# Attention exponentials per 512-column tile instead of per pair, and related changes in a transformer layer with a mixture of experts

### What is the reference?

```python
x = x + attn(layernorm(x), w_aq, w_ak, w_av, w_ao)
x = x + ffn(layernorm(x), router_w, experts_bias, w1, w3, w2, sw1, sw3, sw2)

# attn: 8 heads of width 128, T = 2048
q, k, v = rope(x @ w_aq), rope(x @ w_ak), x @ w_av
s = einsum('bihd,bjhd->bhij', q, k) / 128
s = s - 1e30 * (i < j)                       # causal
p = softmax(s, axis=-1)
r = einsum('bihd,hdm->bim', einsum('bhij,bjhd->bihd', p, v), w_ao)

# ffn: 8 experts and 1 shared expert, hidden width 2048
logits = xf @ router_w.T + experts_bias
cw = top-2 of logits, softmax over the two, 0 for the other experts
moe = sum over e of (cw[:, e] * silu(xf @ w1[e]) * (xf @ w3[e])) @ w2[e]
out = moe + (silu(xf @ sw1) * (xf @ sw3)) @ sw2
```

### Which lines change?

In attention each tile of scores has its own exponential over 512 columns, from its own bank (4 or 5), into its own half of a pT of 1024 columns; the order of TensorE's list is tile by tile. The layernorm uses banks 0 to 3 for every slice. The rows of combine weights are bf16 and their matmul has a bf16 row of ones; the DMA writes to another part of the row. The output transposes use banks 0 and 1, go tile by tile and wait for the last sum of the experts. The staging and the router's raw weights lie elsewhere, the eight PSUM banks are eight tensors, and a smaller identity is loaded.

```diff
--- before.py
+++ after.py
@@ -155,13 +155,15 @@
     csn = nc.alloc_sbuf_tensor("csn", [128, 4096], BF16)
     s_sb = nc.alloc_sbuf_tensor("s_sb", [128, 3072], F32)
     maskm = nc.alloc_sbuf_tensor("maskm", [128, 896], BF16)
-    pT = nc.alloc_sbuf_tensor("pT", [128, 2048], BF16)
-    identb = nc.alloc_sbuf_tensor("identb", [128, 128], BF16)
+    pT = nc.alloc_sbuf_tensor("pT", [128, 1024], BF16)
+    identb = nc.alloc_sbuf_tensor("identb", [8, 16], BF16)
     identf = nc.alloc_sbuf_tensor("identf", [128, 128], F32)
     pmat_sb = nc.alloc_sbuf_tensor("pmat_sb", [128, 128], BF16)
     onesb = nc.alloc_sbuf_tensor("onesb", [128, 1], BF16)
     ones1 = nc.alloc_sbuf_tensor("ones1", [1, 128], F32)
+    ones1b = nc.alloc_sbuf_tensor("ones1b", [1, 128], BF16)
     rwT = nc.alloc_sbuf_tensor("rwT", [128, KC * 8], BF16)
+    rw_raw = nc.alloc_sbuf_tensor("rw_raw", [8, DM], BF16)
     bias_rep = nc.alloc_sbuf_tensor("bias_rep", [128, 8], F32)
     cwtok = nc.alloc_sbuf_tensor("cwtok", [128, 128], F32)
     lg_sb = nc.alloc_sbuf_tensor("lg_sb", [128, 128], F32)
@@ -183,13 +185,10 @@
     mh_sb = nc.alloc_sbuf_tensor("mh_sb", [1, 8], F32)
 
     bigf = big[:, :].bitcast(F32)
-    rw_raw = big[0:8, 16384:16384 + DM]
     csnf = csn[:, :].bitcast(F32)
     sf = s_sb
 
-    PS = nc.alloc_psum_tensor("psall", [128, 4096], F32)
-    ps = [PsBank(PS[:, i * 512:(i + 1) * 512]) for i in range(8)]
-    ps45 = PS[:, 2048:3072]
+    ps = [PsBank(nc.alloc_psum_tensor(f"ps{i}", [128, 512], F32).ap()) for i in range(8)]
 
     stack = ExitStack()
     mk = lambda name: Ch(stack.enter_context(nc.semaphore(name)))
@@ -237,7 +236,7 @@
         bank.frees.append(tok)
         return tok
 
-    t_identb = dma(ld, "sync", identb[:, :], d["c_identb"])
+    t_identb = dma(ld, "sync", identb[0:8, 0:16], d["c_identb"][0:8, 0:16])
     t_identf = dma(ld, "sync", identf[:, :], d["c_identf"])
     t_mask = dma(ld, "sync", maskm[:, :], d["c_mask"])
     t_eb = dma(ld, "sync", sf[0:1, 0:8], d["eb"].rearrange("(a b) -> a b", a=1))
@@ -253,6 +252,7 @@
     b.emit("vector", lambda e: e.memset(onesb[:, :], 1.0), incs=[(dv, 1)])
     b.emit("vector", lambda e: e.memset(zer128[:, :], 0.0), incs=[(dv, 1)])
     t_ones1 = b.emit("vector", lambda e: e.memset(ones1[:, :], 1.0), incs=[(dv, 1)])[0]
+    b.emit("vector", lambda e: e.memset(ones1b[:, :], 1.0), incs=[(dv, 1)])
 
     WQ0, WK0, WVG = 0, 2048, 4096
     wq_flat = d["wq"].rearrange("(kc p) n -> p kc n", p=128)
@@ -352,7 +352,7 @@
                               lambda e, o=xn_sb[:, col:col + 512],
                               i=x_sb[:, col:col + 512]: e.tensor_copy(o, i),
                               waits=t_x_tok, incs=[(dv, 1)])[0]
-            bank_s = ps[(ts % 2) * 2]
+            bank_s = ps[0]
             for kc in range(KC):
                 col = kc * T + tcol
                 bank_prod(bank_s,
@@ -363,7 +363,7 @@
             t_sum = bank_s.ready
             xsq = [sf[:, 2560 + i * 256: 2560 + (i + 1) * 256].bitcast(BF16)
                    for i in range(2)]
-            bank_q = ps[(ts % 2) * 2 + 1]
+            bank_q = ps[1]
             t_xsq_pe = [None, None]
             for kc in range(KC):
                 xa = xsq[kc % 2]
@@ -395,7 +395,7 @@
             t6 = b.emit("vector", lambda e: e.tensor_scalar_mul(U2, U0, -1.0),
                         waits=[t5], incs=[(dv, 1)])[0]
             t7 = b.emit("vector", lambda e: e.tensor_mul(U0, U2, U1), incs=[(dv, 1)])[0]
-            bank_a, bank_b = ps[4 + (ts % 2)], ps[6 + (ts % 2)]
+            bank_a, bank_b = ps[2], ps[3]
             bank_prod(bank_a, lambda e: e.matmul(bank_a.ap[:, :], ones1[:, :], U1,
                                                  start=True, stop=True),
                       waits=[t5, t6, t_ones1])
@@ -588,39 +588,31 @@
                           e.matmul(o, onesb[:, :], r, start=s0, stop=s1_),
                           waits=[tex_], last=s1)
 
-            for kp in range(nkt // 2):
-                for ki in range(2):
-                    kt = 2 * kp + ki
-                    sb_ = ps[4 + ki]
-                    bank_prod(sb_,
-                              lambda e, o=sb_.ap[:, :],
-                              l=ks[:, kt * 128:(kt + 1) * 128],
-                              r=qs[:, qc * 512:(qc + 1) * 512]:
-                              e.matmul(o, l, r, start=True, stop=True),
-                              waits=rope_done[h])
-                    if kt >= 4 * qc:
-                        moff = 384 - 128 * (kt - 4 * qc)
-                        tmk = bank_cons(sb_, "vector",
-                                        lambda e, o=sb_.ap[:, :],
-                                        m=maskm[:, moff:moff + 512]: e.tensor_add(o, o, m),
-                                        waits=[t_mask])
-                        sb_.ready = tmk
-                ptb2 = pT[:, (kp % 2) * 1024: (kp % 2) * 1024 + 1024]
-                w = [t_negmh, ps[4].ready, ps[5].ready] + ps[4].frees + ps[5].frees
-                tex = b.emit("scalar",
-                             lambda e, o=ptb2: e.activation(o, ps45, AF.Exp,
-                                                            bias=negmh[:, 0:1],
-                                                            scale=1.0 / DH),
-                             waits=w, incs=[(ac, 1)])[0]
-                ps[4].frees.append(tex)
-                ps[5].frees.append(tex)
-                for ki in range(2):
-                    kt = 2 * kp + ki
-                    vsl = big[:, kt * 512 + hh * 128: kt * 512 + hh * 128 + 128]
-                    ptb = pT[:, (kp % 2) * 1024 + ki * 512: (kp % 2) * 1024 + ki * 512 + 512]
-                    if pend is not None:
-                        emit_ol(pend, s1=False)
-                    pend = (tex, vsl, ptb, kt)
+            for kt in range(nkt):
+                sb_ = ps[4 + (kt % 2)]
+                bank_prod(sb_,
+                          lambda e, o=sb_.ap[:, :],
+                          l=ks[:, kt * 128:(kt + 1) * 128],
+                          r=qs[:, qc * 512:(qc + 1) * 512]:
+                          e.matmul(o, l, r, start=True, stop=True),
+                          waits=rope_done[h])
+                if kt >= 4 * qc:
+                    moff = 384 - 128 * (kt - 4 * qc)
+                    tmk = bank_cons(sb_, "vector",
+                                    lambda e, o=sb_.ap[:, :],
+                                    m=maskm[:, moff:moff + 512]: e.tensor_add(o, o, m),
+                                    waits=[t_mask])
+                    sb_.ready = tmk
+                ptb = pT[:, (kt % 2) * 512: (kt % 2) * 512 + 512]
+                tex = bank_cons(sb_, "scalar",
+                                lambda e, o=ptb, i=sb_.ap[:, :]:
+                                e.activation(o, i, AF.Exp, bias=negmh[:, 0:1],
+                                             scale=1.0 / DH),
+                                waits=[t_negmh], ch=ac)
+                vsl = big[:, kt * 512 + hh * 128: kt * 512 + hh * 128 + 128]
+                if pend is not None:
+                    emit_ol(pend, s1=False)
+                pend = (tex, vsl, ptb, kt)
             emit_ol(pend, s1=True)
             til = bank_cons(lb, "vector",
                             lambda e, o=invl_row, i=lb.ap[0:1, :]: e.reciprocal(o, i))
@@ -786,7 +778,7 @@
                   waits=[tcw])
         t_cw_rows.append(
             bank_cons(bankt, "vector",
-                      lambda e, o=csnf[0:8, tt * 128:(tt + 1) * 128], i=papt:
+                      lambda e, o=csn[0:8, tt * 128:(tt + 1) * 128], i=papt:
                       e.tensor_copy(o, i)))
 
     if dbg and "xn2" in dbg:
@@ -831,7 +823,6 @@
         w2_tok[(widx, dc)] = dma(wd_w2[par], "gpsimd", dst, src, waits=[w2_free[par]])
 
     eo_mul_tok = [None, None]
-    t_xfinal_dc = [None] * KC
     pf_w1(0, 0)
     pf_w3(0, 0)
     pf_w1(0, 1)
@@ -846,19 +837,19 @@
         nwidx = e_order[ei + 1] if ei + 1 < len(e_order) else None
         if not shared:
             if e_ == 0:
-                cwsrc = csnf[0:1, 0:2048]
+                cwsrc = csn[0:1, 0:2048]
                 tok_cwsrc = list(t_cw_rows)
             else:
-                tok_cp = dma(sw_cw, "sync", csnf[0:1, 0:2048], csnf[e_:e_ + 1, 0:2048],
+                tok_cp = dma(sw_cw, "sync", csn[0:1, 2048:4096], csn[e_:e_ + 1, 0:2048],
                              waits=[(pe, pe.n)] + t_cw_rows)
-                cwsrc = csnf[0:1, 0:2048]
+                cwsrc = csn[0:1, 2048:4096]
                 tok_cwsrc = [tok_cp]
             for tsb in range(NTS):
                 bank = ps[tsb % 2]
                 bank_prod(bank,
                           lambda e, o=bank.ap[:, :],
                           r=cwsrc[0:1, tsb * 512:(tsb + 1) * 512]:
-                          e.matmul(o, ones1[:, :], r, start=True, stop=True),
+                          e.matmul(o, ones1b[:, :], r, start=True, stop=True),
                           waits=tok_cwsrc)
```

(21 more changed lines are left out.)

### Where does the old version spend its time?

The page is one execution under the profiler, slowest core; times in us unless marked ns, Lnnn a source line. Parts: engine busy times, 40 slices in busy tenths (PEclk is TensorE's granted clock), DMA queues, the critical chain, the costliest instruction groups (busy, mean ns, idle before and its releaser), DMA issues.

```text
span 5036.0 us, 47942 instructions; the slowest of 8 cores (5025.5 to 5036.0 us)
## 1 busy us (share of the span) xinstructions
PE 4154.9 (83%) x16650; PEld 1675.2 (33%) x16650; DVE 1557.7 (31%) x2516; ACT 539.8 (11%) x773; POOL 669.9 (13%) x649
## 2 busy tenths in 40 slices
PE   5356556555656559999999999999999999999998
PEld 2121112111111224444444444444444444444443
DVE  4532332333222633223223232232232332322323
ACT  0001110111111001001011011010010110110100
POOL 0620011011100331001011011011010110110100
PEclk9575556555555769999999999999999999999997
DMA  4010000000000124334344334344333343334332
GB/s 95 0 13 0 4 5 0 4 5 4 0 0 6 12 21 40 37 36 40 35 38 38 37 35 38 35 38 38 34 38 38 36 40 35 38 36 40 38 30 76
DMA packets 480747, 142.98 MB, mean 28 GB/s; under 512 B 473738, under 2 KB 476154, under 8 KB 480514
## 3 DMA queue, kind: packets, MB, share of 16 engines
q0 software_dynamic: 475488, 122.72, 26.1%
q1 hardware_dynamic: 5026, 17.20, 0.9%
HBM read 254.15 MB, written 8.39 MB: 52 GB/s over the span
## 4 chain that ended last, share of the span: by engine, by line
PE 77%; DVE 11%; ACT 4%; issue 4%; POOL 3%; DMA 1%; DVEq 0%; ACTq 0%; POOLq 0%; SPq 0%
PE psall L881 20%; PE psall L942 20%; PE psall L894 20%; ACT pT L611 4%; PE psall L482 3%; PE psall L599 2%; PE psall L583 2%; DVE s_sb L626 2%; PE psall L588 2%; DVE psall L605 2%; PE psall L630 1%; DVE xn_sb L353 1%; PE psall L458 1%; POOL pT L530 1%; PE psall L675 1%
## 5 line engine op out<-in xcount | busy, mean ns | idle before, releaser
L881 PE MATMUL psall<-xn_sb,w_sb 128*128 128x512 bf16 x4608 | 1059.3, 383 | 3.8 <-DVE s_sb L865 3.8
L894 PE MATMUL psall<-xn_sb,w_sb 128*128 128x512 bf16 x4608 | 1041.5, 379 | 0.0
L942 PE MATMUL psall<-big,w_sb 128*128 128x512 bf16 x4608 | 1008.3, 382 | 24.8 <-DVE big L916 24.8
L911 DVE TENSOR_TENSOR s_sb<-psall,s_sb 128x512 bf16<-128x512 f32 x512 | 354.2, 692 | 1175.3 <-PE psall L894 1148.6
L222 POOL DMA_DIRECT2D w_sb<-w x360 | 334.5, 933 | 2773.9 <-PE psall L894 1798.3
L942 PEld LDWEIGHTS psall<-big,w_sb 128*128 128x128 bf16 x4608 | 453.9, 98 | 579.3 <-issue 45.2
L881 PEld LDWEIGHTS psall<-xn_sb,w_sb 128*128 128x128 bf16 x4608 | 454.0, 99 | 571.5 <-issue 38.9
L894 PEld LDWEIGHTS psall<-xn_sb,w_sb 128*128 128x128 bf16 x4608 | 450.9, 98 | 543.6
L902 ACT ACTIVATE s_sb<-psall 128x512 bf16<-128x512 f32 x576 | 343.9, 597 | 2635.4 <-PE psall L881 2603.9
L951 DVE TENSOR_TENSOR x_sb<-x_sb,psall 128x512 f32<-128x512 f32 x288 | 198.0, 687 | 836.0 <-PE psall L942 812.7
L583 PE MATMUL psall<-pT,big 128*128 128x512 bf16 x320 | 191.2, 597 | 187.8 <-ACT pT L611 187.8
(11 more groups left out here) (108 smaller groups left out, 1553.6 us busy)
## 6 DMA issues: line engine op xcount, KB each, us to landing
w_sb<-w POOLq DMA_DIRECT2D x288, 256.0 KB, 5.4
w_sb<-w POOLq DMA_DIRECT2D x72, 512.0 KB, 7.4
big<-x SPq DMA_DIRECT2D x4, 2048.0 KB, 14.2
out<-big SPq DMA_DIRECT2D x4, 2048.0 KB, 6.8
w_sb<-wv POOLq DMA_DIRECT2D x2, 1024.0 KB, 20.0
w_sb<-wq POOLq DMA_DIRECT2D x8, 256.0 KB, 4.4
w_sb<-wk POOLq DMA_DIRECT2D x8, 256.0 KB, 6.9
w_sb<-wo POOLq DMA_DIRECT2D x8, 256.0 KB, 4.3
```

Of the source, the lines that this page charges most:

```text
L881: e.matmul(o, l, r, start=s0, stop=s1),
L894: e.matmul(o, l, r, start=s0, stop=s1),
L911: e.tensor_mul(o, i, c),
L942: e.matmul(o, l, r, start=s0, stop=s1),
```

### How long did it take before?

| | |
|---|---|
| time, median of 2 runs | 5315.31 us (5054.69 and 5575.94) |
| time of the profiled execution | 5037.57 us |
| its span, slowest of 8 cores | 5036.0 us (all: 5025.5 to 5036.0) |
| TensorE matmuls busy | 4154.9 us (83%) |
| VectorE busy | 1557.7 us (31%) |
| ScalarE busy | 539.8 us (11%) |
| GpSimd busy | 669.9 us (13%) |
| chain that ended last | TensorE 77%, VectorE 11%, ScalarE 4%, issue 4%, GpSimd 3%, DMA 1% |

### What was expected?

The prediction took a chain of handshakes between TensorE and the exponential to bound the attention loop. From about 5046 us it took 128 (wait), 40 (clock) and 20 (broadcast), added 1 (transposes): 4859, forecast 4860 us, range 4790 to 4940.

### What happened to the run time?

The kernel now needs 4.6% less time.

Timed against the kernel before on the same chips, the changed kernel takes 0.9542 of its time (95% interval 0.9526 to 0.9559): 4804.6 to 4805.7 us against 5030.7 to 5034.9 us. That is about 230 us, or 4.6%, less. In some executions the cores of one die or of both showed a lower clock and took longer, the profiled one of the changed kernel among them, so all times here are of the other executions, and that kernel's profile is read from core 0, on the die that kept its clock, and compared with core 0 of before (5036.0 us).

What follows compares the result with a forecast made beforehand.

Steps and rivals of the forecast that it cites:

- The shorter wait: Attention loop: unmasked pairs 3.47 to 3.09 us, masked 4.72 to 3.30; over 96 and 64 pairs, 128 us saved.
- The clock: Attention loop: TensorE's clock rises in gapless unmasked stretches of up to 12 tiles; 40 us saved, bounds 0 and about 80.
- TensorE without gaps: Attention loop, unmasked: each tile's chain is hidden behind three matmuls, so a pair is TensorE-bound at 3.09 us.
- The strongest case against it: Attention loop: doubled handshakes not hidden, fully serial tiles, 257 us more, about 5300 us; slower by over 2% got chance 0.02.
- The combine-weight broadcast: Experts: one bf16 pass per matmul instead of two 909 ns f32 passes; about 2.5 us for each of 8, 20 us saved.
- The small terms: Output transposes waiting for the last sum cost about 1 us; the layernorm banks give nothing.
- The sum: Whole kernel: about 5046 - 128 - 40 - 20 + 1 = 4859 us.
- The start of the sum: Time of the kernel before, taken as about 5046 us, between the timed 5054.69 and the profiled 5037.57.

### Why was the prediction right, and where its size was off?

The main cause: in the attention loop TensorE had to wait for each pair's exponential, and now it mostly works through that time, and with that its clock rises from 1.2 to 2.4 GHz within each of the last three of the four query blocks of a head. The attention stage fell from 1384.7 to 1160.9 us, 224 of the 240 us between the two profiled cores, and TensorE's wait for the exponentials from 187.8 to 65.5 us. With only the attention loop of the change put into the kernel before, it took 0.9583 of the time (4824.1 us), against 0.9542 for the whole change.

- **The shorter wait.** The prediction counted 0.38 us for each of 96 unmasked pairs of key tiles and 1.42 for each of 64 masked ones, 128 us in all. The trace of after has pairs at the low clock: 2.96 us against 3.47 and, read from the first pair of a block, 3.50 against 4.72, thus 96 x 0.51 + 64 x 1.22 = 127 us. That the sum held is luck, as two errors cancel: unmasked pairs gave more (49 us for 37), as a matmul that follows without a wait took 0.49 us (1.48 us for three) and not 0.515; masked pairs gave less (78 for 91), as the chain was 0.20 us longer, 0.09 of it by the exponential of 512 columns, which took 0.687 us in place of the 0.597 of the SiLU of the same shape, and the rest by the hand-overs.
- **The clock.** This is the term that was mis-sized. The prediction put 40 us, at most 80, on a clock that rises in long stretches without gaps. Measured, block by block in the first of the eight heads: 27.5 us were saved in all (2.0, 5.2, 9.2 and 11.1), of which the shorter wait explains 127 / 8 = 15.9. The remaining 11.6 us a head, 93 us over eight heads, go with the clock. The prediction had limited it to the long unmasked stretches. But the clock rose after the first three to five tiles of each later block and then stayed at 1.00 through the masked tiles, where TensorE was busy for 3.97 of 6 us only; a masked pair took 2.86 us there instead of 3.50. The prediction's TensorE without gaps holds for unmasked pairs at the low clock only: at the high one a pair took 1.99 us, where six matmuls without a wait took 1.69 (in the kernel that holds the scores of two pairs), so part of what the clock gives went into waiting again. That the clock can be worth this much was shown by itself: with the kernel before left as it is, all its waits included, and 800 useless matmuls put into TensorE's waits, the time fell from about 5033 to 4949.9 us. In the kernel before itself, the one block of 32 in which the clock rose ahead of the masked pairs had them at 4.09 us and not 4.72. How the 220 us of the loop divide between wait and clock in the changed kernel itself is worked out from the periods, not measured by a run that holds the clock down.
- **The strongest case against it,** that twice as many handshakes would not be hidden and cost 257 us, did not happen: TensorE's wait for ScalarE fell from 187.8 to 65.5 us. Nor is it the halved exponential that counts. With exponentials of 1024 columns kept and the pairs of scores held two deep in four banks, the kernel took 4798.2 us (one execution); with the exponential split and TensorE's order left in pairs, 4811.2.
- **The combine-weight broadcast** was put at 20 us and the expert stage gave 14.8. At the boundary to the second expert the way from the first broadcast matmul to the steady projections fell by 4.1 us (7.88 to 3.77), at the later ones by 2.5 to 3.0. But the fifteen projection matmuls behind it took 5.58 us instead of 4.70 there, and 5.6 to 6.1 against 4.5 to 5.8 over the experts, as the clock rose later in them: with matmuls busy for 7.4 of 7.9 us in the broadcast before, the clock was 0.76 in the next 5.5 us, and with 2.4 of 3.8 us after the change it was 0.60. From expert to expert 2.2 us were left (347.0 to 344.8).
- **The small terms** held. The output transposes that wait for the last sum cost 0.7 us (1 was predicted), the stage with the second layernorm changed by 0.5 us.
- **The sum.** 128 + 40 + 20 - 1 = 187 us were predicted and about 230 measured, the difference being mostly the clock term, 93 in place of 40. The start of the sum, 5046 us, lay 13 us above the 5033 of the kernel before, which adds to the distance between the 4859 forecast and the 4805 measured.

The Trainium skill, in "TensorE: Matmul & The Clock Gate", Part 1, states that the array's clock has only two levels, half speed and 2.4 GHz, and goes up under sustained work. The trace agrees on the levels: the stretch of 379 to 384 us stands at 0.50, that of 433 to 439 us at 1.00, and values such as 0.66 belong to windows that hold both.

### What carries over to other kernels?

Where a chain of TensorE and ScalarE sets a loop's period, look at the granted clock of the loop beside its waits: a gap of 0.47 us in each 3.47 us period, and longer ones in the masked pairs, went with a clock at half speed in 27 of 32 blocks, and removing it was worth 0.51 us a pair by itself and another 0.97 us by the clock. Two ways of giving TensorE work in the gap did it: releasing each tile on its own, and making the next pair's scores first. The second left the longer and cheaper exponential in place and had the shorter attention stage, 1143.5 against 1160.9 us. When such a saving is estimated, price every step behind the clock's rise at the higher clock, masked tiles too, and not only those that run without gaps.

### What did the runs show of the hardware that was not expected?

The clock did not fall where it would not have risen. In the kernel before, the last query block of the first head had matmuls busy for 26.34 of 37.8 us at clock 0.50 throughout. In the changed kernel, once at 1.00, it stayed there from 433 to 439 us with matmuls busy 3.97 of 6 us and waits of 0.71 us in every masked pair. In the one block of the kernel before where it had risen ahead of the masked pairs, it stayed at 1.00 from 558 to 563 us with matmuls busy for only 1.74 of 5 us and a wait of 2.35 us. The same page of the Trainium skill, in the section "A second HAM failure mode: psum-queue depth-cycling", says that frequent short idles between groups of matmuls can make the clock swing between its levels; in these windows it did not. In the first head it had fallen when the next block began, behind a reciprocal of 3.35 us on one partition that left TensorE idle for 3.67 us: each of the later blocks began at 0.50.

The exponential took 0.687 us for 512 columns and 1.114 for 1024 in these traces, which makes 0.260 us and 0.834 ns a column, where the SiLU of the same shape took 0.597 us for 512. The exponential also reads a column of biases (negmh in its row), the SiLU does not; whether that is the difference no run here shows. The Trainium skill, "VectorE: DVE Perf Modes", in its section on the trn2 errata, gives 172 + columns cycles at 1.2 GHz for ScalarE reading PSUM, an estimate of 0.57 us for 512 columns by that page; the slope agrees, and the fixed part is larger here, as the exponential took 0.687 us.

Work of no use made a kernel faster: 800 matmuls that nothing reads, put where TensorE waited, saved 83 us (about 5033 to 4949.9).
